# Two small additions of a mixture-of-experts loop move from POOL to DVE

**Trace summary.** One profiled execution on the slowest core, in us unless ns is written; L12 is line 12 of the kernel. 1 busy time (PEld: TensorE's weight loads), 2 busy tenths in 40 slices (PEclk: granted clock), 3 DMA queues, 4 the chain that ended last, 5 costly groups with the idle time before them and its releaser, 6 DMA issues.

```text
span 457.1 us, 9339 instructions
## 1 busy us (share of the span) xinstructions
PE 400.4 (88%) x3339; PEld 280.0 (61%) x3339; DVE 259.3 (57%) x550; ACT 202.7 (44%) x413; POOL 124.9 (27%) x182
## 2 busy tenths in 40 slices
PE   6999999999999998779899999999988299687640
PEld 6799999999999997444344444444554144576430
DVE  0554435354434446477899999995585600387760
ACT  2333343433243332682087777787511100587740
POOL 7820000000000001463111111110331273368885
PEclk9899999999999999989999999999999789998965
DMA  5931100111010620069513333230000023600000
GB/s 161 331 36 31 29 29 2 29 29 29 29 29 0 194 83 1 3 184 334 211 37 75 76 75 73 73 73 24 1 2 0 23 105 113 190 20 27 29 30 5
DMA packets 36201, 32.34 MB, mean 71 GB/s; under 512 B 8449, under 2 KB 31585, under 8 KB 35660
## 3 DMA queue, kind: packets, MB, share of 16 engines
q1 hardware_dynamic: 34700, 28.77, 22.6%
q0 software_dynamic: 1472, 3.18, 1.9%
HBM read 18.49 MB, written 13.84 MB: 71 GB/s over the span
## 4 chain that ended last, share of the span: by engine, by line
PE 66%; POOL 12%; DVE 8%; issue 5%; DMA 4%; ACT 3%; POOLq 0%; SPq 0%; DVEq 0%; ACTq 0%
PE PS L838 8%; PE PS L689 5%; PE PS L909 5%; PE PS L708 5%; PE PS L713 5%; PE PS L675 5%; PE PS L726 5%; POOL out L617 4%; PE PS L732 4%; PE PS L822 4%; POOL sorted_rows L594 3%; PE PS L850 3%; DMA ARENA<-sorted_rows 3%; PE PS L845 2%; DVE NM L1366 2%
## 5 line engine op out<-in xcount | busy, mean ns | idle before, releaser
L1042 ACT ACTIVATE ARENA<-PS 128x512 f32<-128x512 f32 (+1 forms) x96 | 58.0, 605 | 121.9 <-PE PS L689 42.5
L1153 ACT ACTIVATE PT<-PS 128x512 f32<-128x512 f32 x128 | 69.8, 601 | 39.0 <-PE PS L909 38.7
L1366 DVE TENSOR_REDUCE NM<-PS 128x4 f32<-128x1024 f32 x66 | 78.1, 1211 | 4.9 <-PE PS L822 4.3
L850 PE MATMUL PS<-XT,IDN 128*128 128x512 f32 (+1 forms) x116 | 54.4, 609 | 7.4 <-issue 7.4
L523 POOL TENSOR_SCALAR VE<-MV 128x4 f32<-128x4 f32 x4 | 0.8, 196 | 155.5 <-DVE MV L1305 155.4
L838 PE MATMUL PS<-PT,VS 128*32 128x256 f32 x512 | 40.9, 391 | 0.0
L850 PEld LDWEIGHTS PS<-XT,IDN 128*128 128x128 f32 x116 | 21.8, 199 | 30.6 <-issue 30.1
L1268 DVE TENSOR_TENSOR ARENA<-PS,IDN 128x512 f32<-128x512 f32 x24 | 16.6, 692 | 38.2 <-PE PS L713 38.2
L909 PE MATMUL PS<-STK 51*128 51x256 bf16 x256 | 35.7, 272 | 1.3 <-ACT PT L1153 0.5
L1277 DVE COPY ARENA<-PS 128x512 f32<-128x512 f32 x22 | 15.2, 692 | 26.8 <-PE PS L732 26.8
L1263 DVE TENSOR_TENSOR ARENA<-PS,MASK 128x512 f32<-128x512 f32 x24 | 15.5, 686 | 23.8 <-PE PS L700 23.8
(11 more groups left out here) (206 smaller groups left out, 735.9 us busy)
## 6 DMA issues: line engine op xcount, KB each, us to landing
ARENA<-in_lw SPq DMA_DIRECT2D x12, 321.0 KB
STK<-key_rows SPq DMA_DIRECT2D x18, 192.0 KB, 3.4
STK<-query_rows SPq DMA_DIRECT2D x18, 192.0 KB, 3.6
sorted_rows<-VS SPq DMA_DIRECT2D x2, 1430.0 KB, 7.3
ARENA<-sorted_rows SPq DMA_DIRECT2D x11, 260.0 KB, 3.0
key_rows<-ARENA SPq DMA_DIRECT2D x6, 384.0 KB, 5.9
query_rows<-ARENA SPq DMA_DIRECT2D x6, 384.0 KB, 5.6
W<-in_w SPq DMA_DIRECT2D x2, 1024.0 KB, 6.3
```

The source lines that it names most:

```text
L850: mm(PS[:, 4, 0:width], IDN[:], XTF[:, 0:width], start=True, stop=True)
L1042: copy = lambda out, in_: nc.scalar.activation(out, in_, ACT.Copy)
L1153: nc.scalar.activation(PT[:, (2 * j + k) % 4], PS[:, 4 + k, :].rearrange("p (h t) -> p h t", h=2), ACT.Exp).then_inc(s_exp, 1)
L1366: nc.vector.tensor_reduce(NM[:, slot, j // 4, :, h:h + 2, j % 2], PS[:, 2 * (j % 2):2 * (j % 2) + 2, :].rearrange("p g (h t) -> p g h t", ...
```

**Starting point.**

| | us |
|---|---|
| median of three runs | 459.2 (458.25 to 459.37) |
| the profiled execution's own time | 459.05 |
| span of its trace | 457.1 |
| busy in the span: PE, DVE, ACT, POOL | 400.4, 259.3, 202.7, 124.9 |
| from 410 to 439 us, 29 us: busy PE, DVE, ACT, POOL | 20.01, 20.41, 20.35, 24.70 |
| 22 scatters of output rows: POOL busy; issue to landing, median and longest | 22.3; 2.2 and 3.5 |

**Task.**

```python
def _ln(x, g, b, eps=1e-05):
    m = x.mean(-1, keepdims=True)
    v = ((x - m) ** 2).mean(-1, keepdims=True)
    return (x - m) / jnp.sqrt(v + eps) * g + b
...
def expert(W1, B1, G, Bt, W2, B2, rsc):
    hh = xr @ W1 + B1
    hh = jax.nn.gelu(_ln(hh, G, Bt), approximate=False)      # norm of the expert rows, F = 256
    return (hh @ W2 + B2) * rsc + xr
...
moe = sel * jnp.sum(wts, axis=-1, keepdims=True)
return _ln(x + moe.reshape(b, s, d), n2_g, n2_b)             # C = 128
...
x = _layernorm(x + _L0_ffn_ref(x, ...), axis=-1)             # the last norm, C = 128
```

**Change tried.** The additions of eps, one for the hidden rows (`VEX[:, u, 0:2]`) and one for the last norm (`VEX[:, u, 2:4]`), leave POOL's function and become two functions of DVE. In a pass DVE runs them after the hidden rows' statistics and ahead of the weighted sum, the block's first. DVE no longer waits for POOL before it takes hidden statistics. POOL keeps two powers and two scatters a pair. The arithmetic and the semaphores' counts are the same.

```diff
@@ POOL
             def hidden_and_block_rstd(i):
                 u = i % 2
                 k = slice(0 if i + 1 < NPAIR else 2, 4 if i >= 2 else 2)
-                if i >= 2:
-                    pool.wait_ge(s_mv4, i - 1)
-                    nc.gpsimd.tensor_scalar(VEX[:, u, 2:4], MVX[:, u, 2:4, SQ], 1.0 / C, EPS, ALU.mult, ALU.add).then_inc(s_vel, 1)
                 if i + 1 < NPAIR:
-                    pool.wait_ge(s_mvx, i + 2)
-                    nc.gpsimd.tensor_scalar(VEX[:, u, 0:2], MVX[:, u, 0:2, SQ], 1.0 / F, EPS, ALU.mult, ALU.add).then_inc(s_vex, 1)
                     pool.wait_ge(s_vex, i + 2)
                 if i >= 2:
                     pool.wait_ge(s_vel, i - 1)
@@ DVE
             def hidden_statistics(m):
                 dve.wait_ge(s_h1, m + 1)
-                if m > 1:
-                    dve.wait_ge(s_vex, m - 1)
                 two_rows(MVX[:, (m - 1) % 2, 0:2, :], PS[:, m % 2, :].rearrange("p (k f) -> p k f", k=2)).then_inc(s_mvx, 1)
+
+            def hidden_variance(m):
+                dve.wait_ge(s_mvx, m + 1)
+                nc.vector.tensor_scalar(VEX[:, (m - 1) % 2, 0:2], MVX[:, (m - 1) % 2, 0:2, SQ], 1.0 / F, EPS, ALU.mult, ALU.add).then_inc(s_vex, 1)
...
+            def block_variance(m):
+                u = (m + 2) % 2
+                dve.wait_ge(s_mv4, m + 1)
+                nc.vector.tensor_scalar(VEX[:, u, 2:4], MVX[:, u, 2:4, SQ], 1.0 / C, EPS, ALU.mult, ALU.add).then_inc(s_vel, 1)
...
             hidden_statistics(0)
+            hidden_variance(0)
             shifts(-1)
             for i in range(NPAIR + 2):
                 if i + 1 < NPAIR:
                     hidden_statistics(i + 1)
+                if i >= 2:
+                    block_variance(i - 2)
+                if i + 1 < NPAIR:
+                    hidden_variance(i + 1)
                 if 0 <= i - 1 < NPAIR:
                     weighted_sum(i - 1)
                 shifts(i)
```

More of the change, by code:

```diff
@@ L316, in build @@
         s_h1 = sem("hidden_done")
-        s_mvx = sem("hidden_mean_variance")
+        s_mvx = sem("hidden_statistics")
         s_vex, s_vel = sem("hidden_variance_plus_eps"), sem("block_variance_plus_eps")
```

**Forecast.** POOL was taken to bound the experts' loop from the fourth pair on. Gains of 3.3 us (six pairs) and 0.8 us (last passes), less 0.3 us (early passes), gave 3.8 us off 459.2: 455.4 us, range 454.4 to 457.1.

**After the run.** Run time went down by 0.76%.

The changed kernel took 454.77 us (median of five runs, 454.20 to 456.02), the kernel before 459.2 us (458.25 to 459.37); the ratio is 0.9924, 95% interval 0.9905 to 0.9943, that is 3.5 us less (2.6 to 4.4). The two medians alone differ by 4.4 us; against the 458.69 us of 23 further runs of the kernel before it would be 3.9 us. The profiled execution took 454.77 us with a span of 453.0 us.

A forecast was written before the change was run, and what follows sets the result against it.

The forecast's parts named there:

- The main cause: Experts' loop from the fourth pair on: POOL bounds it, and the change takes two additions a pair off POOL.
- The pair's new length: POOL-bound pair of the experts' loop: 4.87 us falls by 0.55 us to about 4.32 us.
- Six pairs at 0.55 us each: Six POOL-bound loop passes with both additions: each gets 0.55 us shorter, 3.3 us in all.
- DVE's price and slack: DVE ahead of the weighted sum: both additions take 0.3 us; the variance's 1.18 us slack before the second power stays positive.
- The passes ahead of the scatters: Passes where POOL waited for DVE: the delayed weighted sum may cost 0.1 to 0.2 us in two, about 0.3 in all.
- The last passes: Three last passes, with only the block's addition, which cost 0.27 us on POOL: another 0.8 us gained.
- The strongest other way: DVE's additions take 0.6 us or more a pair, eating the pairs' gain, up to 459.6 us; no separate chance given.

**Why the prediction was right, and where its terms were off.**

**The main cause.** The kernel became 3.5 us faster (454.77 us against 459.2, ratio 0.9924, 0.9905 to 0.9943) because two additions left POOL, which from the fourth pair of the experts' loop on waited for no other engine and so set the length of a pair; the pair went from 4.87 to 4.23 us. Shown by the reverse: with two additions put back on POOL that nothing read or waited for, the pair was 4.84 us and the kernel took 458.27 us, 0.9989 of the time before. With only one of the two additions moved the pair was 4.58 us and the time 455.93 us, 0.9947 of that before. DVE's wait for POOL, which the change takes out too, was out in the first of these runs and back in the second, so it doesn't explain the gain. The prediction named this cause and expected 455.4 us (454.4 to 457.1).

The Trainium skill, page "GPSIMD Engine Reference", section "4.1 Engine selection", advises VectorE rather than GPSIMD for elementwise additions; its factor of about two is for operations with two inputs, and it calls those with one input roughly line-rate. The additions here have one tensor input, and the traces agree with the advice: from start to start one took 0.27 us of POOL's time, and 0.11 to 0.12 us of DVE's. What decided here, though, is that POOL set the pair and DVE waited.

**The pair's new length: 4.32 us expected, 4.23 measured.** The prediction's sum had only the 0.55 us from the first addition's start to the power's. Not counted were the gap between the last scatter and the next instruction, which went from 0.07 to 0.01 us, and the first scatter, which went from 1.06 to 1.03 us; 0.55 + 0.06 + 0.03 = 0.64 us.

**Six pairs at 0.55 us each, 3.3 us expected: 3.2 us gained, partly by luck.** Four of the six intervals from power to power gave 0.64 us, more than expected, and two gave less. One gave 0.22: on entry to the scatters the second power (that of the weighted sum's variance) waited 0.17 us for DVE and so followed the first one 0.20 us later than before, and it and the scatter behind it ran 0.14 and 0.05 us longer than before. One gave 0.40: there the weighted sum started 0.30 us late without a releaser that the profile names. What held it stays open; TensorE's product for it (over at 411.58 us) and the scatters whose buffer it takes over (landed by 411.1 us) were done well before its start at 413.95 us.

**DVE's price and slack.** The additions were put at 0.3 us and cost 0.23. The slack of the variance ahead of the second power, 1.18 us before, was expected to stay positive, though narrowly: 0.29 us were left. Of both figures about 0.08 us are no slack, since that much lies between the variance and a power that waits for it; 0.21 us were really left, as much as DVE's cycle of 4.01 us in the passes ahead of the scatters is shorter than POOL's pair of 4.23. That DVE's work hides behind POOL is shown by the kernel before with both additions also run on DVE as dead work: 0.9997 of its time (0.9987 to 1.0008).

**The passes ahead of the scatters.** There DVE, the second power and DVE again take turns, and one pass grew from 3.87 to 4.01 us, within the 0.1 to 0.2 us that were allowed for each of two. The other is the entry to the scatters, where the delay shows as the smaller gain of 0.22 us above.

**The last passes: 0.8 us expected, 0.56 gained.** For the three last passes, with one addition less each, this term failed. Two of the three gave 0.35 and 0.31 us, the last one cost 0.10 us, for a reason that the prediction didn't consider: TensorE. These are the timelines of TensorE's second product (of the expert layer, one row a tile) for the last pair, first of the changed kernel with DVE's weighted sum and POOL's second power, then of the kernel before:

```profile
436.67 1.19 PE L1012 MATMUL PS<-W,STK 128*128 x4
...
437.76 1.17 PE L1012 MATMUL PS<-W,STK 128*128 x4
...
438.97 0.61 DVE L1535 SCALAR_TENSOR_TENSOR STK<-PS,ARENA 128x128 f32<-128x128 f32 x2 [0.62 <-PE PS L1012]
...
440.32 0.85 POOL L607 TENSOR_TENSOR RS<-VE,NH 128x2 f32<-128x2 f32 x1 [0.16 <-DVE VE L1540]
```

```profile
440.25 0.68 PE L1017 MATMUL PS<-W,STK 128*128 x4
...
440.83 0.66 PE L1017 MATMUL PS<-W,STK 128*128 x4
```

The granted clock by stretch (us; busy time and count of PE, PEld, DVE, ACT, POOL; clock; DMA share; GB/s), first of the changed kernel, then of the kernel before:

```profile
432.00:437.00 5.00, 2.98 (x16) 2.28 (x16) 3.74 (x15) 3.81 (x10) 4.39 (x6) 0.59 0.09 30
437.00:442.00 5.00, 1.93 (x9) 1.57 (x8) 3.82 (x14) 1.23 (x3) 4.24 (x5) 0.50 0.07 26
```

```profile
437.00:442.00 5.00, 2.55 (x15) 1.87 (x14) 3.54 (x14) 3.30 (x9) 4.35 (x6) 0.84 0.08 30
```

At half the clock (1.2 GHz instead of 2.4) the last product ran at 1.17 to 1.19 us a tile instead of 0.66 to 0.68. With the POOL pair shorter and the product longer, DVE waited 0.62 us for it and POOL 0.16 us for DVE. The kernel with only the block's addition moved shows the same wait (0.57 us). The kernel with four more DVE additions ran this product at 0.66 to 0.68 us, and there the last interval took 3.90 us, 0.33 less than before, where the changed kernel needed 4.33: with the product at the higher clock the last interval gained as the other two did. In the kernel before the clock had fallen too, for the product of the pair ahead (1.09 and 1.16 us a tile), but was back for the last one. In the changed kernel TensorE was busy for 2.14 us of the 5 us before the fall (427 to 432, granted clock 1.00); why the clock fell at that point in one execution and later in another can't be told from these runs.

**The strongest other way.** The prediction gave it as: DVE's additions take 0.6 us or more a pair, DVE and POOL take turns, and the gain is used up. The mechanism exists, but it takes more work on DVE to use up the gain. With four more additions, 0.47 us in all, DVE's cycle had just caught up with POOL's: the pairs were 4.25 us and the time 0.9927 of that before. With twelve more, about 1.08 us in all, the second power waited 0.45 us for DVE, the pairs were 4.82 to 4.89 us, and the time was 460.81 us, 1.0044 of that before (1.0028 to 1.0059). Since DVE's own cycle starts at 4.01 us with both additions in it, and POOL's pair before was 4.87 us, an estimate is that 4.87 - 4.01 = 0.86 us beyond them use up what the pairs gained; the twelve added 0.85 us.

**What to carry to other kernels.**

When an engine waits for no other engine over several passes, an instruction is worth its spacing there, from start to start and with the gap in front of it, not its busy time; here 0.64 us a pair for two additions of 0.19 and 0.20 us. Before moving the work, find the consumer that the receiving engine serves next and subtract both the time given and the time taken from its slack: 1.18 - 0.64 - 0.23 = 0.31 is about the 0.29 us that the trace shows. Take the hand-over off as well, here 0.08 us, before you call it slack. Then look at the passes in which the engine isn't full yet or no longer is, since other engines set those.

**What the hardware showed that was not expected.**

Small operations on DVE that don't depend on each other overlap in these traces: the dead additions of 128x2, 0.15 to 0.17 us long, cost about 0.06 to 0.07 us each (0.24 us for four, 0.85 us for twelve), while the two that wait for the statistics start 0.11 to 0.12 us apart.

The second power on POOL (128x2) took 0.69 us directly behind another operation and 0.81 to 0.85 us after a wait of 0.16 us or more, and the scatter behind the longer one 1.11 to 1.12 instead of 1.03 us. This is no rule for POOL's operations: the first power (128x4) took 1.01 us after a wait of 2.00 us and 1.05 us after none. What makes the difference isn't shown.

A scatter holds POOL for about 1 us and lands 2.2 us after its issue (median, longest 3.4). By the Trainium skill, page "Perfetto Trace Analysis", section "DMA Instruction — SWDGE (GPSIMD)", the profiled end of such an instruction is the end of descriptor generation, not that of the transfer; the trace agrees in that POOL's part ends at about 1 us, more than 1 us before the landing.
